# A graph attention layer: ScalarE takes its score sums ahead of its value weighting, and SyncE's block moves get a byte table and deeper rings

**Profiler page.** The page is one execution under the profiler, slowest core; times in us unless marked ns, Lnnn a source line. Parts: engine busy times, 40 slices in busy tenths (PEclk is TensorE's granted clock), DMA queues, the critical chain, the costliest instruction groups (busy, mean ns, idle before and its releaser), DMA issues. The chain is left out here.

```text
span 2740.8 us, 52316 instructions
## 1 busy us (share of the span) xinstructions
PE 2458.4 (90%) x9682; PEld 1438.2 (52%) x9682; DVE 2130.5 (78%) x4316; ACT 1845.7 (67%) x10551; POOL 1710.5 (62%) x1651
## 2 busy tenths in 40 slices
PE   8999999788898898889888998889889986999997
PEld 3444444345555555555555555555555554555554
DVE  5114222399999899889989998999989984999997
ACT  1111111288998899789988998899989983544443
POOL 3001000288888788778878887888878862566665
PEclk9999999999999999999999999999999999999999
DMA  4444332498898898788878888888889861344442
GB/s 172 163 104 168 120 118 115 172 316 280 285 294 277 271 298 285 247 267 278 289 253 279 290 289 272 275 285 286 292 263 294 288 226 54 120 127 123 123 129 89
DMA packets 250169, 608.21 MB, mean 222 GB/s; under 512 B 56179, under 2 KB 92147, under 8 KB 249758
## 3 DMA queue, kind: packets, MB, share of 16 engines
q0 software_dynamic: 130960, 435.20, 46.6%
q1 hardware_dynamic: 117774, 167.97, 20.5%
q10 hardware_dynamic: 1152, 2.10, 0.2%
HBM read 735.92 MB, written 176.96 MB: 333 GB/s over the span
## 5 line engine op out<-in xcount | busy, mean ns | idle before, releaser
L573 POOL DMA_INDIRECT ring<-kv_tab,idx x880 | 911.2, 1035 | 213.8 <-issue 165.0
L665 PE MATMUL ps_a<-ring,oht 128*128 128x260 f32 x3520 | 884.3, 395 | 104.5 <-DVE R L802 71.8
L713 ACT ACTIVATE ring<-ring 128x64 f32<-128x64 f32 x3520 | 844.6, 242 | 129.6 <-DVE ring L736 123.4
L665 PEld LDWEIGHTS ps_a<-ring,oht 128*128 128x128 f32 x3520 | 652.3, 193 | 348.3 <-issue 255.8
L615 PE MATMUL ps_qx<-qr,oh 128*128 x2640 | 664.8, 389 | 132.7 <-DMA qr<-q_d 87.5
L688 ACT ACTIVATE ring<-ring,wts 128x65 f32<-128x65 f32 x2640 | 673.7, 335 | 0.0
L713 ACT ACTIVATION_READ_ACCUMULATOR ring<-ring 128x1 f32 x3520 | 660.2, 188 | 0.0
L736 DVE TENSOR_TENSOR ring<-ps_qx,ring 128x1024 f32<-128x1024 f32 x440 | 533.2, 1212 | 56.0 <-PE ps_qx L615 41.8
L594 POOL TENSOR_TENSOR ring<-ring,wts 128x520 f32<-128x520 f32 x440 | 471.1, 1071 | 143.0 <-DVE oht L729 114.0
L615 PEld LDWEIGHTS ps_qx<-qr,oh 128*128 128x128 bf16 x2640 | 257.9, 101 | 410.6 <-issue 187.8
L802 DVE SCALAR_TENSOR_TENSOR R<-R,keep_t,ps_a 128x520 f32 x440 | 328.8, 747 | 81.3 <-issue 38.0
(11 more groups left out here) (150 smaller groups left out, 2428.0 us busy)
## 6 DMA issues: line engine op xcount, KB each, us to landing
qr<-q_d SPq DMA_DIRECT2D x440, 384.0 KB
a_d<-R SPq DMA_DIRECT2D x440, 260.0 KB
locb<-loc_d SPq DMA_DIRECT2D x220, 128.0 KB
kv_tab<-ring SPq DMA_DIRECT2D x49, 516.0 KB, 2.7
ring<-in_x SPq DMA_DIRECT2D x98, 256.0 KB, 2.7
q_d<-ring POOLq DMA_DIRECT2D x49, 384.0 KB, 2.6
ring<-kv_tab,idx POOLq DMA_INDIRECT x880
ring<-a_d SPq DMA_DIRECT2D x49, 260.0 KB, 3.5
```

Source lines behind the costliest of these rows:

```text
L573: pool.indirect_dma_start(out=row_at(n), out_offset=None, in_=kv_tab, in_offset=bass.IndirectOffsetOnAxis(ap=idx[:, b % 3, n % J:n % J + 1 ...
L665: ins = nc.tensor.matmul(ps_a[:, n, 0:W // 2], oht[:, u % 2, i, :], vv[:, i, 4 * n:4 * n + 4, :].rearrange("p h d -> p (h d)"), start=(i = ...
L713: ins = nc.scalar.activation(prod, prod, ACT.Copy, accum_out=est[:, s // G % 2, h, j + i:j + i + 1])
```

**Starting point.**

| | before |
|---|---|
| median of the runs | 2737.42 us (2735.39 to 2749.3) |
| profiled execution | 2742.63 us, span 2740.8 us |
| PE busy, 600 to 2200 us | 1411.22 us of 1600, granted clock 0.98 |
| VectorE busy, 600 to 2200 us | 1460.53 us |
| ScalarE busy, 600 to 2200 us | 1431.51 us |
| GpSimd busy, 600 to 2200 us | 1306.02 us |
| share of the DMA engines, 600 to 2200 us | 0.86, 280 GB/s |
| TensorE idle before `expand` (L615), whole run | 132.7 us, of it 87.5 us until a transfer from q_d into qr |

**Reference program.**

```python
q = (h @ Wq).reshape(n, H, DK); k = (h @ Wk).reshape(n, H, DK); v = (h @ Wv).reshape(n, H, DK)
e = jnp.einsum('ehd,ehd->eh', k[src], q[dst]) / np.sqrt(DK)
m = jax.ops.segment_max(e, dst, num_segments=n)
ex = jnp.exp(e - m[dst])
z = jax.ops.segment_sum(ex, dst, num_segments=n)
attn = ex / z[dst]
a = jax.ops.segment_sum(attn[:, :, None] * v[src], dst, num_segments=n).reshape(n, DM)
x = _layernorm(h + a @ Wo, ln1_g, ln1_b)
f = jax.nn.relu(x @ W1 + b1) @ W2 + b2
y = _layernorm(x + f, ln2_g, ln2_b)
# the output is _layernorm(h + y), without gain and bias
```

**Modification.** On ScalarE an iteration now runs: the exponentials of a batch if due, the score sums of step `it`, the batch's small copies, and the weighting of step `it - 13`. Before, the weighting came ahead of the copies and the sums. The ring `qr` has 8 slots in place of 4, so that a block's q is fetched 7 steps ahead in place of 3, the ring of local indices has 4 in place of 2, and R keeps 4. The table of moves holds bytes in place of 32-bit integers, the store's columns stand 14 rows later so that both moves of an iteration lie in one row, and SyncE loads 24 registers once in four iterations in place of three registers twice in each. To make room, b2 and the block row live in a part of the ring that the edge stage overwrites.

```diff
@@ -24,10 +24,13 @@
 LAG = G + 5
 LEAD = 4
 OH = 4
-SLOTS = 4
+SLOTS, RSLOTS = 8, 4
+LOCS = 4
+ROUND = 4
 AHEAD = SLOTS - 1
 PARTS = 3
 LANES, UNITS = 10, 6
+TURNS = -(-(STEPS + LAG + 2) // ROUND) * ROUND
 KEEP_K = LANES // 2
 KEEP_V = LANES * (UNITS - 2) // 2
 GS = LANES
...
@@ -66,11 +69,11 @@
             if eng is nc.gpsimd and not isinstance(n, int):
                 eng.nop(nofuse=True)
 
-    def load8(eng, regs, table, at):
+    def load8(eng, regs, table, at, top):
 
         n = min(8, STEPS - at)
         eng.load(regs[:n], table[0:1, at:at + n])
-        return [eng.snap(r, min_val=0, max_val=SLOTS - 1) for r in regs[:n]]
+        return [eng.snap(r, min_val=0, max_val=top) for r in regs[:n]]
 
     def dram(name, shape, dt):
         return nc.dram_tensor(name, shape, dt, kind="Internal").ap()
...
@@ -86,21 +89,21 @@
     a_d = dram("a_d", (BLOCKS, P, W), f32)
 
     with ctx:
-        R = sb("R", [P, SLOTS, W])
+        R = sb("R", [P, RSLOTS, W])
         qr = sb("qr", [P, SLOTS, PARTS, D], bf16)
         ring = sb("ring", [P, LANES, UNITS, W])
         oh = sb("oh", [P, OH, 2, P], bf16)
-        locb = sb("locb", [P, 2, 4 * P], bf16)
+        locb = sb("locb", [P, LOCS, 4 * P], bf16)
         oht = sb("oht", [P, 2, 2, P])
         loc_t = sb("loc_t", [P, 2 * STEPS], bf16)
         keep_t = sb("keep_t", [P, STEPS])
-        blk_row = sb("blk_row", [1, TROWS], i32)
-        slots = sb("slots", [1, STEPS], i32)
-        moves = sb("moves", [1, STEPS, 6], i32)
+        qslots = sb("qslots", [1, STEPS], u8)
+        rslots = sb("rslots", [1, STEPS], u8)
+        moves = sb("moves", [1, TURNS, 6], u8)
         wo = sb("wo", [P, KC, D])
         w1 = sb("w1", [P, KC, DFF])
         w2 = sb("w2", [P, FC, D])
-        gain = sb("gain", [P, 5, D])
+        gain = sb("gain", [P, 4, D])
         idx = sb("idx", [P, 3, J], i32)
         masks = sb("masks", [P, 2, RT], bf16)
         Xe = sb("Xe", [P, P + 1])
...
@@ -469,13 +476,18 @@
                     split(t)
                 dve.wait_ge(s_tld, 32)
                 brow, same = row_f[0:1, 0:TROWS], row_f[0:1, TROWS:2 * TROWS - 1]
-                link(dve, v.tensor_copy(brow, blk_row[:]))
+                qslot, rslot = (row_f[0:1, n * TROWS:(n + 1) * TROWS].bitcast(i32) for n in (3, 4))
+                link(dve, v.tensor_copy(brow, blk_row))
                 link(dve, v.tensor_tensor(same, brow[:, 1:TROWS], brow[:, 0:TROWS - 1], ALU.is_equal))
-                v.tensor_single_scalar(slots[:], blk_row[:, 0:STEPS], SLOTS - 1, ALU.bitwise_and)
-                for n, (at, change) in enumerate(((AHEAD, AHEAD - 1), (0, 0))):
-                    v.tensor_scalar_min(moves[:, :, 3 * n], brow[:, at:at + STEPS], float(BLOCKS - 1))
-                    v.tensor_single_scalar(moves[:, :, 3 * n + 1], blk_row[:, at:at + STEPS], SLOTS - 1, ALU.bitwise_and)
-                    v.tensor_scalar(moves[:, :, 3 * n + 2], same[:, change:change + STEPS], -1.0, 1.0,
+                v.tensor_single_scalar(qslot, blk_row, SLOTS - 1, ALU.bitwise_and)
+                link(dve, v.tensor_single_scalar(rslot, blk_row, RSLOTS - 1, ALU.bitwise_and))
+                v.tensor_copy(qslots[:], qslot[:, 0:STEPS])
+                v.tensor_copy(rslots[:], rslot[:, 0:STEPS])
+                for n, (at, change, late_by, table) in enumerate(((AHEAD, AHEAD - 1, 0, qslot), (0, 0, LAG + 1, rslot))):
+                    to = moves[:, late_by:late_by + STEPS]
+                    v.tensor_scalar_min(to[:, :, 3 * n], brow[:, at:at + STEPS], float(BLOCKS - 1))
+                    v.tensor_copy(to[:, :, 3 * n + 1], table[:, at:at + STEPS])
+                    v.tensor_scalar(to[:, :, 3 * n + 2], same[:, change:change + STEPS], -1.0, 1.0,
                                     ALU.mult, ALU.add).then_inc(s_moves, 1)
                 dve.wait_ge(s_moves, 2)
                 for t in range(TURN + 3, BLOCKS):
...
@@ -525,19 +537,20 @@
 
             @block.sync
             def _(sp):
-                regs = [sp.alloc_register(f"sp_move{n}") for n in range(6)]
+                regs = [sp.alloc_register(f"sp_move{n}") for n in range(6 * ROUND)]
                 tops = (BLOCKS - 1, SLOTS - 1, 1)
                 for it in range(STEPS + LAG + 2):
-                    s, r = it, it - LAG - 1
+                    s, r, at = it, it - LAG - 1, it % ROUND * 6
+                    if it % ROUND == 0:
+                        sp.load(regs, moves[0:1, it:it + ROUND].rearrange("a r n -> a (r n)"))
                     if s < STEPS:
-                        sp.load(regs[0:3], moves[0:1, s, 0:3])
-                        blk, slot, new = (sp.snap(x, min_val=0, max_val=top) for x, top in zip(regs[0:3], tops))
+                        blk, slot, new = (sp.snap(x, min_val=0, max_val=top) for x, top in zip(regs[at:at + 3], tops))
                         wait(sp, s_qx, s)
                         sp.dma_start(qr[:, ds(slot, 1)].rearrange("p a k n -> p (a k) n"), q_d[ds(blk, 1)].rearrange("b p k n -> (b p) k n"),
                                      cond=new).then_inc(s_q[s % SLOTS], 16)
-                    if it % 2 == 0 and it // 2 + 2 < STEPS // 2:
-                        c = it // 2 + 2
-                        wait(sp, s_oh, 2 * (c - 1))
+                    if it % 2 == 0 and it // 2 + LOCS < STEPS // 2:
+                        c = it // 2 + LOCS
+                        wait(sp, s_oh, 2 * (c - LOCS + 1))
                         load_loc(sp, c)
                     b = it // G
                     if it % G == 1 and b >= 1 and b + 2 < BATCHES:
...
@@ -549,14 +562,14 @@
                         wait(sp, s_cin, b - 1)
                         load_masks(sp, b)
                     if r >= 0 and r < STEPS:
-                        sp.load(regs[3:6], moves[0:1, r, 3:6])
-                        blk, slot, done = (sp.snap(x, min_val=0, max_val=top) for x, top in zip(regs[3:6], tops))
+                        blk, slot, done = (sp.snap(x, min_val=0, max_val=top) for x, top in zip(regs[at + 3:at + 6], (BLOCKS - 1, RSLOTS - 1, 1)))
                         wait(sp, s_acc, r + 1)
                         sp.dma_start(a_d[ds(blk, 1)].rearrange("b p w -> (b p) w"), R[:, ds(slot, 1)].rearrange("p a w -> p (a w)"),
-                                     cond=done).then_inc(s_rst[r % SLOTS], 16)
+                                     cond=done).then_inc(s_rst[r % RSLOTS], 16)
                 for n in range(SLOTS):
                     sp.wait_ge(s_q[n], 16 * (STEPS // SLOTS))
-                    sp.wait_ge(s_rst[n], 16 * (STEPS // SLOTS))
+                for n in range(RSLOTS):
+                    sp.wait_ge(s_rst[n], 16 * (STEPS // RSLOTS))
 
             @block.gpsimd
             def _(pool):
...
@@ -605,7 +618,7 @@
 
                 def expand(s):
                     if s % 8 == 0:
-                        slot[:] = load8(pe, regs, slots, s)
+                        slot[:] = load8(pe, regs, qslots, s, SLOTS - 1)
                     wait(pe, s_oh, s + 1)
                     wait(pe, s_mul, s - 1)
                     if s >= AHEAD:
...
@@ -679,15 +692,16 @@
                         wait(act, s_df, b + 1)
                         wait(act, s_sel, b)
                         nc.scalar.activation(df[0:ROWS, 1:2], df[0:ROWS, 0:1], ACT.Exp, scale=SCALE).then_inc(s_fe, 1)
-                    if u >= 0:
-                        j = 2 * u % J
-                        wait(act, s_wts, u // G + 1)
-                        vv = v_at(u)
+                    if s < STEPS:
+                        j = 2 * s % J
+                        wait(act, s_mul, s + 1)
+                        wait(act, s_eT, s // G - 1)
+                        kk = k_at(s)
                         for i in range(2):
-                            for h in range(W_DVE + W_POOL, HEADS):
-                                ins = nc.scalar.activation(vv[:, i, h, :], vv[:, i, h, :], ACT.Copy,
-                                                           scale=wts[:, u // G % 2, h * J + j + i:h * J + j + i + 1])
-                        ins.then_inc(s_wa, 1)
+                            for h in range(SUM_DVE, HEADS):
+                                prod = kk[:, i, h * DK:(h + 1) * DK]
+                                ins = nc.scalar.activation(prod, prod, ACT.Copy, accum_out=est[:, s // G % 2, h, j + i:j + i + 1])
+                        ins.then_inc(s_reda, 1)
                     d = stage(it, 1)
                     if d is not None:
                         wait(act, s_endT, d + 1)
...
@@ -702,16 +716,15 @@
                         wait(act, s_cc, d + 1)
                         wait(act, s_df, d)
                         nc.scalar.activation(cs[0:ROWS, :], ps_m[0:ROWS, cc_at:cc_at + 2], ACT.Copy).then_inc(s_cs, 1)
-                    if s < STEPS:
-                        j = 2 * s % J
-                        wait(act, s_mul, s + 1)
-                        wait(act, s_eT, s // G - 1)
-                        kk = k_at(s)
+                    if u >= 0:
```

(49 more changed lines are left out.)

**Effect.** New time over old: 1.1869, so slower.

The changed kernel takes 3255.4 us (median; 3253.2 to 3258.54) against 2743.36 us for the kernel before in the same runs: a ratio of 1.1869, 95% interval 1.1828 to 1.1911. It is 512 us slower, where 410 us slower had been forecast. (The 2737.42 us shown ahead is the median of three of the four runs of the kernel before; with the fourth it is 2743.36.)

A forecast was written before the change was run, and what follows sets the result against it. The prediction took a two-iteration chain through ScalarE's weighting to bound the edge stage: 4.43 us plus 0.42 batch work, 4.85 a step against 3.92. That is 0.93 more, 410 us over 440 steps, giving 3150 us, range 3040 to 3240.

The forecast's parts named there:

- this loop: Edge stage: ScalarE's weighting behind its sums closes a chain through TensorE and VectorE in two iterations, before three; 4.43 us a step.
- The length of the chain: Edge stage: 8.85 us for two steps, 4.43 a step; with batch work 4.85 us, against 3.92 before.
- the two handovers: Term of the edge stage's two-step chain: about 0.35 us, an estimate.
- the stretch from add to product: Term of the edge stage's chain on VectorE: 1.80 us from add to next product.
- the batch work: VectorE's scans and maxima between add and product, and the copy delaying the weighting: 3.4 us over eight steps, 0.42 a step.
- The step that failed: Edge stage: VectorE, ScalarE and TensorE will all idle more; no time was put to it.
- The deeper rings and the byte table: Deeper q ring can remove TensorE's 87.5 us idle before expand, little of it counting for VectorE; byte table on no path seen.
- The batch's copies: ScalarE, edge stage: the batch's copy now delays the weighting as well; counted within the 3.4 us over eight steps.
- The way to the other side: TensorE and VectorE have slack to take the weighting late, only q waits vanish: 2650 us; chance of faster by over 0.5% 0.05.

**Why the prediction was right in its direction and short in its size.**

**The main cause.** ScalarE's weighting of step it - 13 was put behind its score sums of step it. Those sums wait for VectorE's product of step it, TensorE's sum of the iteration waits for the weighting, VectorE's next add waits for TensorE, and the next-but-one product comes behind that add. The loop through three engines is closed in two iterations instead of three, and one turn of it, 9.35 us in the trace, is now 4.68 us a step, more than the 3.92 us that a step took before, when VectorE was busy 1460.53 of 1600 us and set the pace. With this order alone put into the kernel before (2744.37 us there), it took 3257.23 us, against 3255.4 us for the full change; with the order taken out of the full change it took 2658.06 us; and with the order kept but the weighting done one step ahead, so that the loop again has three iterations, 2762.98 us. The prediction named this loop before the run, and these three runs bear it out.

The Trainium skill, "PSUM — Partial Sum Buffer", section "Engine vs sequencer instructions", says that ScalarE's, VectorE's and GpSimd's queues are strictly first in, first out. The trace agrees: ScalarE's weighting started at 1513.71 us, right behind the eight score sums of its iteration, though it uses nothing that they make.

**The length of the chain.** The prediction added 8.85 us for two steps from durations of the old trace. One turn measured 9.35 us: the two handovers took 0.46 us instead of the estimated 0.35, and the stretch from add to product 2.20 us instead of 1.80, because it held a one-hot matrix (0.35 us long) and a batch instruction (0.22 us). The one-hot matrix, made every second step, had no term of its own; the batch work was priced apart at 0.42 us a step. Together this made 4.85 us a step, 38.8 us for a batch of eight. Batches in which TensorE kept its clock took 39.40 us, so this sum was 0.6 us a batch short, some 33 us over 55 batches. Four turns of 9.35 us would leave only 2.0 us a batch for the batch work, where 3.4 us had been put. By that turn two errors of opposite sign stand in the sum, and that it came within 0.6 us is partly luck.

**The step that failed.** The prediction said that VectorE, ScalarE and TensorE would idle more, and gave that idle time no price. It had one: TensorE's granted clock. Of the 440 value sums of eight matmuls each, 65 took over 2.1 us, together 93.0 us above the usual 1.99; before it was 15 of 440 and 14.1 us. TensorE's sum stands on the chain, so that a batch with one or two such sums takes 40.98 to 41.62 us and not 39.40. With TensorE's long waits filled by needless matmuls the batch took 39.47 us on average and the kernel 3183.15 us. The term missing from the sum was thus 72 us or a little more, most of the 105 us between the forecast 3150 us and the measured 3255.4, and the range's upper end of 3240 us was too low for want of it. The other 33 us are those of the chain's length. The trace of the kernel before had the price in it: TensorE waited 1.91 us for a transfer ahead of an `expand`, and the value sum right behind that took 3.55 us.

```profile
1514.59 1.56 PE L615 MATMUL ps_qx<-qr,oh 128*128 x6 [1.91 <-DMA qr<-q_d]
1515.94 3.55 PE L665 MATMUL ps_a<-ring,oht 128*128 128x260 f32 x8
```

The Trainium skill, "TensorE: Matmul & The Clock Gate", section "Part 1: The HAM clock gate (the "warmup" mystery)", says that the throttled state is the default and that activity releases it. By that rule a change which makes TensorE wait must be priced at both levels, and the trace agrees: the granted clock was 0.54 of full in the stretch after 3.72 us of idle time, and 1.00 on average from 600 to 2200 us once the four long waits of a batch were filled.

**The deeper rings and the byte table.** The prediction held that little of TensorE's 87.5 us of waits for q counted for VectorE. With the table and the rings alone the kernel took 2658.06 us against 2744.37, 86 us less. That this is nearly the 87.5 us does not mean that the waits for q made it up. VectorE's idle time ahead of the product, until TensorE's `expand`, went from 41.8 to 1.9 us, and ahead of the add, until TensorE's value sum, from 30.8 to 4.7 us. Its idle time ahead of the one-hot matrices, which are made from the ring of local indices, went from 41.2 us to nothing; ahead of the rescaling of a block's sums 20.4 us were new. So the prediction put too little to the waits for q, and had no term for the other ring that became deeper. In the changed kernel none of the gain shows in the time (3255.4 us with table and rings, 3257.23 without), and the batches without a slow value sum take 39.4 us either way, so the misjudgement had no consequence for the forecast. Table and rings were not tried apart, nor was the steadier clock (one value sum over 2.1 us left, of 15) parted from the missing waits.

**The batch's copies.** The prediction let the copy delay the weighting. With the weighting one step ahead another effect of their new place could be read: VectorE waited 99 us for the two copies over the whole run, and the kernel took 2762.98 us where the one with the old order, in which VectorE never waited for them, took 2658.06. In the changed kernel these waits lie within a longer ring of waits; what they add there was not tried.

**The way to the other side.** It was that TensorE and VectorE would take the late weighting without loss and only the waits for q would vanish, at 2650 us. That time is the one of table and rings without the new order (2658.06 us); with the new order the slack was not there, as a product stands, by way of the weighting, TensorE's sum and the add, behind the score sums of two steps before.

**What to carry to other kernels.**

In a software pipeline over several in-order engines, moving one block within one engine's iteration changes how many iterations lie between a result and its use. Before such a move, walk every loop through the engines, add its durations and handovers, and divide by its iterations: here 9.35 us over three is 3.12 us, under the 3.92 us of a step, and over two it is 4.68 us, above it. If the order is wanted for itself, shift the block's step by one, so that the loop keeps its iterations (2762.98 us here, though the old order with the same table and rings took 2658.06); and where a forecast says that TensorE will idle between bursts, price the matmuls behind the wait at its lower clock as well.

**What the runs showed of the hardware.**

The clock fell although TensorE was busy 1146.41 us of the 1600 from 600 to 2200 us, with a mean granted clock of 0.95 there. Filling only the longest wait of each batch moved the fall to another sum of the batch (3.60 us instead of 1.99) and won nothing, although no idle stretch of TensorE was longer than 2.88 us there from 600 to 2200 us; filling the four long waits removed it. Needless matmuls on the engine that waits made the kernel 72 us faster, 3183.15 against 3255.4 us, because that engine is on the chain and was not busy all the time. It is no remedy here, as the right order without them takes 2658.06 us.
